# Two id rows spread by TensorE, table halves first on their queue, and high parts of four tables in halves

## The chip, the cores and the metric

The kernel runs on one core of one Trainium2 chip. The metric is the device time of one execution in microseconds (us), as the median of several runs.

## What is computed

The reference is the tower of a recommendation model for 512 samples: 26 embedding rows are looked up by id and put beside the dense features, all pairs of the 27 vectors are multiplied, and three layers follow.

```python
e = jnp.stack([tbl_0[ids[:, 0]], ..., tbl_25[ids[:, 25]]], axis=1)       # 512 x 26 x 128
combined = jnp.concatenate([dense_features[:, None, :], e], axis=1)      # 512 x 27 x 128
interactions = jnp.einsum('bnd,bmd->bnm', combined, combined)
z = jnp.concatenate([dense_features, interactions[:, _TRIU_I, _TRIU_J]], axis=1)
h = jnp.concatenate([z, r_dense_features], axis=1)
h = jnp.maximum(h @ W_top1 + b_top1, 0.0)                                # 607 -> 512
h = jnp.maximum(h @ W_top2 + b_top2, 0.0)                                # 512 -> 256
y = h @ W_top3
```

## The kernel before, in words

Twelve fields with tables of 1000 rows (`HOT`, here numbered 0 to 11 as s) aren't gathered but multiplied. Such a table lies in SBUF as 128 partitions by C = 8 chunks by 128 columns. For each chunk c a one-hot matrix (rows of the chunk by 512 samples) is made, and TensorE multiplies table chunk by one-hot matrix. To keep the precision a table is split in a high part (`table_hi`, a copy by ScalarE that rounds to fp32r) and a low part (`table_lo`, the difference, by VectorE); each chunk so takes two matmuls of 512 columns per field, `hot` (L586), high at L600 and low at L602. The fourteen other fields are fetched by 56 indirect DMAs from GpSimd's queue (L343), 14 for each of four tiles of 128 samples, by the ids in `ids_i`; TensorE turns the fetched rows (`turn`, L569) in groups of four or two fields.

Fields go in six pairs. For a pair one instruction makes both one-hot matrices of a chunk by comparing the ids with the row number (`one_hots_made`, VectorE, L365, 128x1024). The ids stand in `ids_bc`, where each of the 128 partitions holds the ids of all samples, so they are copied to all partitions by a broadcasting DMA (`load_hot_ids`, L253). The last chunk of each pair (the last two of pair 0) is made by ScalarE instead, with a square (`squared`, L459, into `square`, shown as h) and a Relu (`hot_last`, L469).

All engines are programmed by hand, and the order in which each works is the order of its code:

- **SyncE's queue** (L290): `ids_i` (L299), then the first halves of tables 0 and 1 (L302, 256 KB each, semaphores `half_landed`), their second halves (L304), table 2 (L296), the ids of fields 2 and 3 (L311), then table after table, each waiting for the landing of the one three before it, and from table 5 on for the low parts that free its buffer. Behind them come dense features and weights.
- **ScalarE** (L443): it issues the broadcast of ids 0 and 1 (L444), loads its activation table and tries a Square (L446), then makes the high parts of tables 0 and 1 in halves (L499, L502), then square, Relu, high part of table 2 (`high_part`, L493), square, Relu, high part of table 3, and so on.
- **VectorE** (L349): the row numbers (L351), then one-hot matrices, with the low parts (`low_part`, L377) put between them by `LOW_BEHIND`: two behind chunk 0, two behind chunk 2, and so on. The low part of table 0 or 1 goes in four pieces of 128x256.
- **TensorE** (L568): 12 matmuls of a 128x128 identity (L675, `WARM`), then `hot` for c = 0 to 7, of field 0 and field 1 in turn, then the next pair, with the turns of gathered groups between them (`BEHIND`).

The order of the first two chunks on VectorE matters to what follows: one-hot of chunk 0, low part of table 0, low part of table 1 (which waits for the high part of table 1's first half), one-hot of chunk 1. After the pairs come the products of all vectors of a sample (`gram_products`, L622), which go through a DRAM scratch into `pairs`, and the layers (`layer`, L652, L663, L669).

Of the kernel before, what the change touches and what calls it, by code (L numbers as in the profile page):

```python
# [11 lines left out]
ACT = mybir.ActivationFunctionType  # L12

P = 128
# [22 lines left out]
def dlrm_tower(nc, ids, hot_ids, dense, hot_tables, tables, w1_in, w2_in, vec_in, scratch, out):  # L37
# [3 lines left out]
    T = B // P  # L41
    COLD = cold_fields(F)
    S = len(HOT)
    C = -(-tables[HOT[0]].shape[0] // P)
# [43 lines left out]
    PARTS = [4, 4] + [2] * (S - 2)  # L88
# [8 lines left out]
    LEAD = 4  # L97

    HALVES = 2

    WARM = 12

    IDS_FIRST = (2, 4, S)
# [3 lines left out]
    with ExitStack() as ctx:  # L107
        def sb(name, shape, dt):
            return ctx.enter_context(nc.sbuf_tensor(name, shape, dt))

        def ps(name, shape, dt):
            return ctx.enter_context(nc.psum_tensor(name, shape, dt))

        def sem(name):
            return ctx.enter_context(nc.semaphore(name))

        ids_i = sb("ids_i", [P, T, F], I32)
        ids_bc = sb("ids_bc", [P, S, B], I16)
        ident = sb("ident", [P, P], F32)
# [4 lines left out]
        table = sb("table", [P, TABLES, C, D], F32)  # L124
        table_hi = sb("table_hi", [P, SPLITS, C, D], F32R)
        table_lo = sb("table_lo", [P, SPLITS, C, D], F32R)
        one_hot = sb("one_hot", [P, C, 2, B], F32R)
# [8 lines left out]
        h2 = sb("h2", [P, 2, O2, P], F32)  # L136
        y = sb("y", [1, P, T], F32)

        turned = [ps(f"turned{i}", [P, 4, P], F32) for i in range(2)]
        gram = [ps(f"gram{i}", [P, 4 * P], F32) for i in range(GANGS)]  # L140
        acc = [ps(f"acc{i}", [P, B], F32) for i in range(2)]

        ids_landed = sem("ids_landed")
        hot_ids_landed = [sem(f"hot_ids_landed{i}") for i in range(len(IDS_FIRST))]
        table_landed = [sem(f"table_landed{s}") for s in range(S)]
# [3 lines left out]
        rest_landed = sem("rest_landed")  # L149
        group_landed = [[sem(f"group_landed{t}_{j}") for j in range(NG)] for t in range(T)]  # L150
        ident_zero = sem("ident_zero")
        ident_ready = sem("ident_ready")
        iota_ready = sem("iota_ready")
        rows_ready = sem("rows_ready")
        tried = sem("tried")
        hi_ready = sem("hi_ready")
# [96 lines left out]
        def load_hot_ids(queue, i):  # L253

            a, b = (0, *IDS_FIRST)[i:i + 2]
            src = hot_ids[a:b, :].rearrange("(o s) b -> o s b", o=1).to_broadcast([P, b - a, B])
            queue.dma_start(ids_bc[:, a:b, :], src).then_inc(hot_ids_landed[i], 16)
# [32 lines left out]
        @block.sync  # L290
        def _(sp):
            def load_table(s):
                if s >= TABLES:

                    sp.wait_ge(lo_ready, low_at[s - TABLES, PARTS[s - TABLES] - 1])
                sp.dma_start(table[:, s % TABLES, :, :],  # L296
                             hot_tables[:, s * C:(s + 1) * C, :]).then_inc(table_landed[s], 16)

            sp.dma_start(ids_i[:], ids.rearrange("(p t) f -> p t f", t=T)).then_inc(ids_landed, 16)  # L299
            half = C // HALVES  # L300
            for s in (0, 1):
                sp.dma_start(table[:, s, 0:half, :], hot_tables[:, s * C:s * C + half, :]).then_inc(half_landed[s], 16)  # L302
            for s in (0, 1):
                sp.dma_start(table[:, s, half:C, :], hot_tables[:, s * C + half:s * C + C, :]).then_inc(table_landed[s], 16)  # L304
            for s in range(2, S):
                if s >= AHEAD:

                    sp.wait_ge(table_landed[s - AHEAD], 16)
                load_table(s)
                if s == 2:  # L310
                    load_hot_ids(sp, 1)  # L311
                if s == 3:
                    load_hot_ids(sp, 2)
                if s == 5:
                    sp.dma_start(dense_t[:], dense).then_inc(dense_landed, 16)
            sp.dma_start(w1[:], w1_in).then_inc(w1_landed, 16)
            sp.dma_start(w2[:], w2_in).then_inc(rest_landed, 16)
            sp.dma_start(vec[:], vec_in).then_inc(rest_landed, 16)

            for t in range(T):  # L320
                write(sp, t, (0, 1))
                repack(sp, t, (0, 1) if t == T - 1 else range(REPACKS))

            sp.wait_ge(acc_kept, len(layers))
            sp.dma_start(out.rearrange("(a b) o -> a (b o)", a=1),
                         y[:].rearrange("a p t -> a (p t)")).then_inc(out_written, 16)
            sp.wait_ge(out_written, 16)
# [21 lines left out]
        def _(dve):  # L349
            dve.wait_ge(iota_ready, 1)  # L350
            nc.vector.tensor_copy(row_of[:], row_of_i[:]).then_inc(rows_ready, 1)  # L351
            dve.wait_ge(rows_ready, 1)

            def ids_there(s):

                if s in (0, *IDS_FIRST):
                    dve.wait_ge(hot_ids_landed[(0, *IDS_FIRST).index(s)], 16)

            def one_hots_made(p, c, h):
# [6 lines left out]
                                        None, ALU.is_equal).then_inc(hot_dve, 1)  # L366

            def low_part(s, i):
                if s < 2:
                    dve.wait_ge(hi_ready, i * HALVES // PARTS[s] * 2 + s + 1)  # L370
                elif i == 0:
                    dve.wait_ge(hi_ready, s + 3)
                    if s >= SPLITS:

                        dve.wait_ge(hot_used, used_at[s - SPLITS, C - 1, None])
                cs = slice(i * C // PARTS[s], (i + 1) * C // PARTS[s])
                nc.vector.tensor_tensor(table_lo[:, s % SPLITS, cs, :], table[:, s % TABLES, cs, :],  # L377
                                        table_hi[:, s % SPLITS, cs, :], ALU.subtract).then_inc(lo_ready, 1)
# [62 lines left out]

        @block.scalar
        def _(act):  # L443
            load_hot_ids(act, 0)  # L444
            act.wait_ge(ident_ready, 1)
            nc.scalar.activation(square[:, 0, 0:1], ident[:, 0:1], ACT.Square).then_inc(tried, 1)  # L446
            act.wait_ge(tried, 1)

            def squared(s, h=None, c=C - 1):

                n = act_at[s, c, h]
                if n == 1:
                    act.wait_ge(rows_ready, 1)
                if not h and s in (0, *IDS_FIRST):
                    act.wait_ge(hot_ids_landed[(0, *IDS_FIRST).index(s)], 16)
                if n > 1:

                    act.wait_ge(hot_act, n - 1)
                nc.scalar.activation(square[:, :, hot_columns(s, h)], ids_bc[:, s:s + 2, hot_samples(h)],  # L459
                                     ACT.Square, scale=-1.0, bias=row_of[:, c:c + 1]).then_inc(hot_square, 1)  # L460
# [27 lines left out]
            def high_part(s):  # L488
                act.wait_ge(table_landed[s], 16)
                if s >= SPLITS:  # L490

                    act.wait_ge(hot_used, used_at[s - SPLITS, C - 1, None])
                nc.scalar.activation(table_hi[:, s % SPLITS, :, :], table[:, s % TABLES, :, :],  # L493
                                     ACT.Copy).then_inc(hi_ready, 1)

            half = C // HALVES
            for s in (0, 1):
# [4 lines left out]
                nc.scalar.activation(table_hi[:, s, half:C, :], table[:, s, half:C, :], ACT.Copy).then_inc(hi_ready, 1)  # L502
            squared(0, c=C - 2)
            hot_last(0, c=C - 2)
            high_part(2)
            squared(0)
            hot_last(0)
            high_part(3)
            squared(2)
            keep_hot(0)  # L510
            keep_hot(1)
# [56 lines left out]
        def _(pe):  # L568
# [17 lines left out]
            def hot(s, c, h):  # L586
                if c == 0 and s >= 4:

                    pe.wait_ge(hot_kept, kept_at[(s, 0) if h else (s - 4, None)])
                if s < 2 and c % (C // HALVES) == 0:  # L590
                    pe.wait_ge(hi_ready, c * HALVES // C * 2 + s + 1)
                elif c == 0 and not h:
                    pe.wait_ge(hi_ready, s + 3)
                first = s // 2 * 2
                if (first, c, h) in act_at:
                    pe.wait_ge(hot_act, act_at[first, c, h])
                else:
                    pe.wait_ge(hot_dve, made_at[first, c, h])
                picked = one_of_hots(s, c, h)
                nc.tensor.matmul(hot_bank(s, h), table_hi[:, s % SPLITS, c, :], picked, start=(c == 0), stop=False)  # L600
                pe.wait_ge(lo_ready, low_at[s, c * PARTS[s] // C])
                nc.tensor.matmul(hot_bank(s, h), table_lo[:, s % SPLITS, c, :], picked,  # L602
                                 start=False, stop=(c == C - 1)).then_inc(hot_used, 1)
# [67 lines left out]
                last.then_inc(acc_ready, 1)  # L671

            pe.wait_ge(ident_ready, 1)
            for _ in range(WARM):
                nc.tensor.matmul(acc[0][:, 0:P], ident[:], ident[:], start=True, stop=True)  # L675
            for s, c, h in picks:
                if h == 1:
                    break
# [76 lines left out]
```

## Time and profile before

| | |
|---|---|
| median of 3 runs | 107.13 us (106.82 to 107.31) |
| the profiled execution's own time | 107.33 us |
| its span in the trace | 105.5 us |
| TensorE matmul busy | 99.8 us, 95% of the span |
| VectorE, ScalarE busy | 64.5 us, 42.9 us |
| DMA | 16.41 MB, mean 155 GB/s |

The profiled execution is 1.8 us longer than its span, since the span begins with the first instruction seen and ends with the last; differences in the span are taken to be differences in the time. Times in the trace count from the start of the span. An instruction that overlaps its follower is given with its full latency, so that a matmul of 512 columns is shown with 0.39 us where the next one starts 0.23 us after it.

### The profile page before, as it was taken

How to read it: one execution, taken by the hardware profiler on the slowest of the kernel's cores; microseconds unless marked ns; L12 is line 12 of the kernel's file. 1: busy time of each engine (PE TensorE's matmuls, PEld its weight loads, DVE VectorE, ACT ScalarE, POOL GpSimd, SP SyncE). 2: the span in 40 equal slices, each digit the busy share in tenths (PEclk: the TensorE clock that was granted, in tenths of full speed). 3: DMA queues.
4: the chain of work that ended last, by engine and by line, in shares of the span. 5: the costliest groups of instructions: out<-in, count | busy, mean ns of one | idle time of the engine just before them, and what ended most of it. 6: DMA issues, size and time to landing. Idle time of an engine off the chain costs nothing.

```text
span 105.5 us, 3587 instructions
## 1 busy us (share of the span) xinstructions
PE 99.8 (95%) x1568; PEld 88.3 (84%) x1568; DVE 64.5 (61%) x129; ACT 42.9 (41%) x70; POOL 58.8 (56%) x63
## 2 busy tenths in 40 slices
PE   4968999999999999999999999999999998989992
PEld 4945688878888889999999999998989977988890
DVE  1059999999999998997284212833253742222442
ACT  5059998987928918999121121010100010100000
POOL 3177877777777787778777777777771000000000
PEclk9999999999999999999999999999999999999999
DMA  1999999983864996211112752642144300152000
GB/s 40 246 384 329 363 391 377 328 315 110 272 222 87 398 384 221 62 37 47 53 56 54 221 117 61 208 126 62 51 136 138 68 6 0 23 157 68 0 0 1
DMA packets 8241, 16.41 MB, mean 155 GB/s; under 512 B 4257, under 2 KB 4257, under 8 KB 7970
## 3 DMA queue, kind: packets, MB, share of 16 engines
q1 hardware_dynamic: 5776, 11.35, 31.4%
q0 software_dynamic: 1792, 3.67, 12.5%
q10 hardware_dynamic: 658, 1.16, 3.4%
q8 instruction: 12, 0.20, 0.7%
q14 instruction: 3, 0.02, 0.1%
HBM read 14.41 MB, written 1.77 MB: 153 GB/s over the span
## 4 chain that ended last, share of the span: by engine, by line
PE 83%; DMA 10%; DVE 2%; issue 1%; ACTq 1%; SPq 1%; ACT 1%
PE gram L622 16%; PE acc L600 11%; PE turned L600 11%; PE acc L602 11%; PE turned L602 10%; PE acc L652 6%; PE acc L663 6%; DMA table<-in_hot 5%; PE turned L583 3%; PE gram L583 3%; PE acc L633 2%; DMA scratch<-gram_s 2%; DMA pairs<-scratch 2%; PE acc L669 2%; PE turned L652 2%; PE gram L652 1%
## 5 line engine op out<-in xcount | busy, mean ns | idle before, releaser
L343 POOL DMA_INDIRECT rows<-in_tbl,ids_i x56 | 58.0, 1035 | 20.2 <-issue 16.8
L365 DVE TENSOR_SCALAR one_hot<-ids_bc,row_of 128x512 fp32r<-128x512 int16 (+1 forms) x55 | 33.1, 631 | 5.0 <-DMA ids_bc<-in_hot_ids 4.1
L600 PE MATMUL turned<-one_hot,table_hi 128*128 128x512 f32 (+1 forms) x64 | 21.3, 352 | 1.2 <-ACT table_hi L499 0.8
L600 PE MATMUL acc<-one_hot,table_hi 128*128 128x512 f32 (+1 forms) x64 | 20.8, 345 | 0.0
L602 PE MATMUL turned<-one_hot,table_lo 128*128 128x512 f32 (+1 forms) x64 | 20.6, 340 | 0.0
L602 PE MATMUL acc<-one_hot,table_lo 128*128 128x512 f32 (+1 forms) x64 | 20.3, 336 | 0.0
L622 PE MATMUL gram<-vecs_t 128*27 128x27 f32 x1024 | 17.1, 227 | 0.5 <-issue 0.5
L377 DVE TENSOR_TENSOR table_lo<-table,table_hi 128x512 fp32r<-128x512 f32 (+1 forms) x28 | 16.7, 602 | 1.2 <-ACT table_hi L499 0.9
L622 PEld LDWEIGHTS gram<-vecs_t 128*27 128x27 f32 x1024 | 15.8, 150 | 2.0 <-issue 0.6
L553 ACT ACTIVATE gram_s<-gram 128x216 f32<-128x216 f32 x8 | 2.8, 352 | 31.1 <-PE gram L622 27.4
L600 PEld LDWEIGHTS turned<-one_hot,table_hi 128*128 128x128 f32 x64 | 12.1, 189 | 3.8 <-ACT table_hi L499 1.3
L414 DVE TENSOR_SCALAR h<-acc,vec 128x128 f32<-128x128 f32 x20 | 7.0, 351 | 13.4 <-PE acc L652 7.8
L602 PEld LDWEIGHTS turned<-one_hot,table_lo 128*128 128x128 f32 x64 | 12.1, 189 | 1.6 <-DVE table_lo L377 0.5
L600 PEld LDWEIGHTS acc<-one_hot,table_hi 128*128 128x128 f32 x64 | 12.1, 189 | 1.3
L602 PEld LDWEIGHTS acc<-one_hot,table_lo 128*128 128x128 f32 x64 | 12.1, 190 | 1.2
L429 DVE COPY gram_s<-gram 128x216 f32<-128x216 f32 x8 | 3.1, 383 | 15.5 <-PE gram L622 15.5
L652 PE MATMUL acc<-pairs,w 117*128 117x128 f32 x72 | 10.3, 276 | 0.4 <-issue 0.4
L493 ACT ACTIVATE table_hi<-table 128x1024 fp32r<-128x1024 f32 x10 | 10.2, 1050 | 0.3 <-DMA table<-in_hot 0.3
L652 PEld LDWEIGHTS acc<-pairs,w 117*128 117x128 f32 x72 | 9.1, 191 | 0.5 <-issue 0.5
L459 ACT ACTIVATE h<-ids_bc,row_of 128x1024 f32<-128x1024 int16 (+1 forms) x9 | 8.7, 963 | 0.0
L663 PE MATMUL acc<-h,w 128*128 128x128 f32 x64 | 8.4, 279 | 0.0
L469 ACT ACTIVATE one_hot<-h 128x1024 fp32r<-128x1024 f32 (+1 forms) x9 | 7.8, 870 | 0.1
(40 smaller groups left out, 79.0 us busy)
## 6 DMA issues: line engine op xcount, KB each, us to landing
table<-in_hot SPq DMA_DIRECT2D x10, 512.0 KB, 5.5
w<-in_W_top SPq DMA_DIRECT2D x1, 1280.0 KB, 7.7
table<-in_hot SPq DMA_DIRECT2D x4, 256.0 KB, 5.5
ids_bc<-in_hot_ids SPq DMA_DIRECT2D x1, 1024.0 KB, 7.8
rows<-in_tbl,ids_i POOLq DMA_INDIRECT x56, 4.2
scratch<-gram_s SPq DMA_DIRECT2D x8, 108.0 KB, 2.1
scratch<-gram_s ACTq DMA_DIRECT2D x8, 108.0 KB, 2.5
pairs<-scratch SPq DMA_DIRECT2D x4, 156.0 KB
```

The lines of the kernel that those rows point to most:

```text
L343: pool.indirect_dma_start(rows[:, t % RINGS, COLD.index(f), :], None, tables[f], bass.IndirectOffsetOnAxis(ap=ids_i[:, t, f:f + 1].bitcast ...
L365: nc.vector.tensor_scalar(two_of_hots(2 * p, c, h), ids_bc[:, 2 * p:2 * p + 2, hot_samples(h)], row_of[:, c:c + 1], None, ALU.is_equal).th ...
L377: nc.vector.tensor_tensor(table_lo[:, s % SPLITS, cs, :], table[:, s % TABLES, cs, :], table_hi[:, s % SPLITS, cs, :], ALU.subtract).then_ ...
L414: last = nc.vector.tensor_scalar(to[:, t % 2, o, :], layer_bank(kind, t, o), vec[:, bias:bias + 1], 0.0, ALU.add, ALU.max)
L459: nc.scalar.activation(square[:, :, hot_columns(s, h)], ids_bc[:, s:s + 2, hot_samples(h)], ACT.Square, scale=-1.0, bias=row_of[:, c:c + 1 ...
L469: nc.scalar.activation(two_of_hots(s, c, h), square[:, :, hot_columns(s, h)], ACT.Relu, scale=-1.0, bias=1.0).then_inc(hot_act, 1)
L493: nc.scalar.activation(table_hi[:, s % SPLITS, :, :], table[:, s % TABLES, :, :], ACT.Copy).then_inc(hi_ready, 1)
L600: nc.tensor.matmul(hot_bank(s, h), table_hi[:, s % SPLITS, c, :], picked, start=(c == 0), stop=False)
L602: nc.tensor.matmul(hot_bank(s, h), table_lo[:, s % SPLITS, c, :], picked, start=False, stop=(c == C - 1)).then_inc(hot_used, 1)
L622: last = nc.tensor.matmul(gram[k][G * s:G * s + N, i * N:i * N + N], one, one, start=True, stop=True)
L652: last = nc.tensor.matmul(bank, w1[0:R, 2 + c, oc], pairs[:, t % 2, :, c * G:c * G + G], start=False, stop=(c == 2))
L663: last = nc.tensor.matmul(bank, w2[:, c, oc], h1[:, t % 2, c, :], start=(c == 0), stop=(c == O1 - 1))
```

## The change

1. The ids of fields 0 and 1 are no longer copied to 128 partitions by a DMA of 256 KB. A DMA of 2x512 int16 lands in two partitions of `ids_bc` (L467 of the changed kernel). VectorE casts them to fp32r (L370). `chosen`, a 2 x 2 x 128 matrix that is 1 where the first two indices agree, is made from the identity (L367). TensorE multiplies `chosen` by the ids, one matmul of 512 columns per field (L711), which puts row s of the ids in all 128 partitions of the PSUM tile `acc[s]`. ScalarE copies field 0 from there to `ids_bc` (L473), VectorE field 1 (L372), and both wait for both before the first use.
2. `ids_i` goes from the head of SyncE's queue to ScalarE's queue, behind the two rows. So the halves of tables 0 and 1 lead SyncE's queue.
3. The high parts of tables 2 and 3 are made in halves too, and behind both squares and Relus of pair 0.
4. The identity matmuls go from 12 to 4 before the two spreading matmuls and 4 behind them, in a PSUM tile `gram[0]`.

```diff
@@ tiles
+        first_ids = ids_bc[0:2, 0, :]
+        first_ids_f = one_hot[0:2, C - 1, 0, :]
+        chosen = one_hot[0:2, C - 1, 1, 0:2 * P].rearrange("k (s p) -> k s p", s=2)
@@ sync
-            sp.dma_start(ids_i[:], ids.rearrange("(p t) f -> p t f", t=T)).then_inc(ids_landed, 16)
             half = C // HALVES
@@ vector
             dve.wait_ge(rows_ready, 1)
+            dve.wait_ge(ident_ready, 1)
+            nc.vector.tensor_copy(chosen, ident[0:2, 0:2].rearrange("k (s o) -> k s o", o=1).to_broadcast([2, 2, P])
+                                  ).then_inc(chosen_ready, 1)
+            dve.wait_ge(hot_ids_landed[0], 16)
+            nc.vector.tensor_copy(first_ids_f, first_ids).then_inc(first_ids_ready, 1)
+            dve.wait_ge(ids_spread, 2)
+            nc.vector.tensor_copy(ids_bc[:, 1, :], acc[1][:]).then_inc(ids_kept_dve, 1)
@@ vector, ids_there
-                if s in (0, *IDS_FIRST):
+                if s == 0:
+                    dve.wait_ge(ids_kept_act, 1)
+                    dve.wait_ge(ids_kept_dve, 1)
+                if s in IDS_FIRST:
@@ scalar
-            load_hot_ids(act, 0)
+            act.dma_start(first_ids, hot_ids[0:2, :]).then_inc(hot_ids_landed[0], 16)
+            act.dma_start(ids_i[:], ids.rearrange("(p t) f -> p t f", t=T)).then_inc(ids_landed, 16)
             act.wait_ge(ident_ready, 1)
             nc.scalar.activation(square[:, 0, 0:1], ident[:, 0:1], ACT.Square).then_inc(tried, 1)
             act.wait_ge(tried, 1)
+            act.wait_ge(ids_spread, 1)
+            nc.scalar.activation(ids_bc[:, 0, :], acc[0][:], ACT.Copy).then_inc(ids_kept_act, 1)
@@ scalar
             squared(0, c=C - 2)
             hot_last(0, c=C - 2)
-            high_part(2)
             squared(0)
             hot_last(0)
-            high_part(3)
+            for i in range(HALVES):
+                for s in (2, 3):
+                    act.wait_ge(table_landed[s], 16)
+                    nc.scalar.activation(table_hi[:, s, i * half:(i + 1) * half, :], table[:, s, i * half:(i + 1) * half, :],
+                                         ACT.Copy).then_inc(hi_ready, 1)
@@ tensor
             pe.wait_ge(ident_ready, 1)
-            for _ in range(WARM):
-                nc.tensor.matmul(acc[0][:, 0:P], ident[:], ident[:], start=True, stop=True)
+            for _ in range(WARM // 3):
+                nc.tensor.matmul(gram[0][:, 0:P], ident[:], ident[:], start=True, stop=True)
+            pe.wait_ge(chosen_ready, 1)
+            pe.wait_ge(first_ids_ready, 1)
+            for s in (0, 1):
+                nc.tensor.matmul(acc[s][:], chosen[:, s, :], first_ids_f, start=True, stop=True).then_inc(ids_spread, 1)
+            for _ in range(WARM // 3):
+                nc.tensor.matmul(gram[0][:, 0:P], ident[:], ident[:], start=True, stop=True)
```

The waits on `hi_ready` (L370 and L591 before) are renumbered for the four tables in halves.

VectorE's first instructions before, with the semaphores that each waits for (`hot_ids_landed0` is the landing of the ids, `hi_ready` counts high parts):

```order
L351 CAST row_of<-row_of_i 128x8 [waits iota_ready]
L365 TENSOR_SCALAR one_hot<-ids_bc,row_of 128x1024 [waits hot_ids_landed0,rows_ready]
L377 TENSOR_TENSOR table_lo<-table,table_hi 128x256 [waits hi_ready] x2
L365 TENSOR_SCALAR one_hot<-ids_bc,row_of 128x1024 x2
L377 TENSOR_TENSOR table_lo<-table,table_hi 128x256 [waits hi_ready] x2
```

VectorE's first instructions in the changed kernel:

```order
L364 CAST row_of<-row_of_i 128x8 [waits iota_ready]
L367 CAST one_hot<-ident 2x256 [waits ident_ready,rows_ready]
L370 CAST one_hot<-ids_bc 2x512 [waits hot_ids_landed0]
L372 CAST ids_bc<-acc 128x512 [waits ids_spread]
L388 TENSOR_SCALAR one_hot<-ids_bc,row_of 128x1024 [waits ids_kept_dve,ids_kept_act]
L400 TENSOR_TENSOR table_lo<-table,table_hi 128x256 [waits hi_ready] x2
L388 TENSOR_SCALAR one_hot<-ids_bc,row_of 128x1024 x2
```

Three casts stand ahead of the first one-hot matrix, and the rest follows in the old order.

ScalarE from its first DMA to the square of pair 1 in the changed kernel (before, the two 128x1024 high parts stood each behind one Relu, with `table_landed2` and `table_landed3`):

```order
L467 DMA ids_bc<-in_hot_ids 2x512
L468 DMA ids_i<-in_ids 128x104
L470 ACT_TABLE_LOAD
L470 ACTIVATE h<-ident 128x1 [waits ident_ready]
L473 ACTIVATE ids_bc<-acc 128x512 [waits ids_spread,tried]
L528 ACTIVATE table_hi<-table 128x512 [waits half_landed0]
...
L498 ACTIVATE one_hot<-h 128x1024 [waits hot_square]
L539 ACTIVATE table_hi<-table 128x512 [waits table_landed2]
L539 ACTIVATE table_hi<-table 128x512 [waits table_landed3]
L539 ACTIVATE table_hi<-table 128x512 [waits table_landed2]
L539 ACTIVATE table_hi<-table 128x512 [waits table_landed3]
```

A second DMA is issued ahead of the activation table, one copy out of PSUM stands ahead of the first high part, and four half high parts stand in a row.

## Rows read from the trace of the kernel before

**Rows 1.** The page: TensorE's granted clock in 40 slices, 9 is full

```profile
PEclk9999999999999999999999999999999999999999
```

**Rows 2.** What TensorE waited for, 0 to 68 us: us in total, times, longest

```profile
PE turned L600 <- ACT table_hi L499: 0.8, 1, 0.8
PE turned L600 <- DVE one_hot L365: 0.4, 1, 0.4
```

**Rows 3.** The chain of waits, followed back from 16 us: start us, us, what

```profile
1.19 0.43 SPq L302
...
1.67 5.36 DMA table<-in_hot
...
7.05 0.64 ACT table_hi L499
...
7.71 0.42 DVE table_lo L377
8.14 0.88 DVE one_hot L365
...
9.06 0.50 PE turned L600
```

**Rows 4.** VectorE's and ScalarE's timelines: start us, us, instruction, [idle before <-releaser]

```profile
1.15 0.28 DVE L351 CAST row_of<-row_of_i 128x8 f32<-128x8 int32 x1 [1.15 <-POOL row_of_i L332]
5.50 0.92 DVE L365 TENSOR_SCALAR one_hot<-ids_bc,row_of 128x1024 fp32r<-128x1024 int16 x1 [4.08 <-DMA ids_bc<-in_hot_ids]
...
15.51 0.68 DVE L377 TENSOR_TENSOR table_lo<-table,table_hi 128x512 fp32r<-128x512 f32 x1
...
67.48 0.69 DVE L420 COPY vecs_t<-turned 128x512 f32<-128x512 f32 x1
...
6.15 0.63 ACT L499 ACTIVATE table_hi<-table 128x512 fp32r<-128x512 f32 x1 [3.47 <-DMA table<-in_hot]
...
11.01 1.04 ACT L493 ACTIVATE table_hi<-table 128x1024 fp32r<-128x1024 f32 x1
```

**Rows 5.** DMA issues at 0.7 us and the page's row of the scratch: KB, us to landing

```profile
ids_bc<-in_hot_ids ACTq DMA_DIRECT2D x1, 256.0 KB, 4.7
ids_i<-in_ids SPq DMA_DIRECT2D x1, 52.0 KB, 3.8
...
scratch<-gram_s SPq DMA_DIRECT2D x8, 108.0 KB, 2.1
```

**Rows 6.** DMA queues, 0 to 3 us: packets, MB, share of the 16 engines

```profile
q10 hardware_dynamic: 66, 0.13, 15.2%
q1 hardware_dynamic: 105, 0.04, 14.7%
```

**Rows 7.** Stretches of 1 us: busy of each engine, granted clock, DMA share, GB/s

```profile
1.00:2.00 1.00, 0.55 (x2) 0.55 (x3) 0.28 (x1) 0.82 (x1) 0.40 (x2) 1.00 0.21 29
2.00:3.00 1.00, 1.00 (x7) 1.00 (x6) 0.00 (x0) 0.67 (x2) 0.00 (x0) 1.00 0.69 146
3.00:4.00 1.00, 1.00 (x7) 1.00 (x7) 0.00 (x0) 0.00 (x0) 0.00 (x0) 1.00 0.84 154
4.00:5.00 1.00, 1.00 (x7) 1.00 (x7) 0.00 (x0) 0.00 (x0) 0.16 (x1) 1.00 0.95 322
```

**Rows 8.** SyncE's waits and the last DMA's issue, at the end of the span

```profile
SPq L107 <- DMA out_y<-y: 0.9, 1, 0.9
...
103.98 0.24 SPq L325 DMA_DIRECT2D out_y<-y  x1
```

**Rows 9.** The identity matmuls (L675) alone, in stretches of 0.5 us

```profile
2.00:2.50 0.50, 0.50 (x5) 0.50 (x4) 1.00 0.43 114
5.00:5.50 0.50, 0.50 (x7) 0.50 (x6) 1.00 1.02 361
```

**Rows 10.** TensorE's timeline: a turn of gathered rows

```profile
41.71 0.60 PE L583 MATMUL gram<-ident,rows 128*128 128x128 f32 x4
```

**Rows 11.** The gather issued at 32.98 us, and its us to landing

```profile
rows<-in_tbl,ids_i POOLq DMA_INDIRECT x1, 7.4
```

More of the change, by code:

```diff
@@ L99, in dlrm_tower @@
     HALVES = 2
+    IN_HALVES = 4
+    highs = [(s, i) for p in range(IN_HALVES // 2) for i in range(HALVES) for s in (2 * p, 2 * p + 1)]
+    highs += [(s, None) for s in range(IN_HALVES, S)]
+    hi_at = {u: n + 1 for n, u in enumerate(highs)}
     WARM = 12
@@ L151, in dlrm_tower @@
         ident_zero = sem("ident_zero")
+        chosen_ready = sem("chosen_ready")
+        first_ids_ready = sem("first_ids_ready")
+        ids_spread = sem("ids_spread")
+        ids_kept_act = sem("ids_kept_act")
+        ids_kept_dve = sem("ids_kept_dve")
         ident_ready = sem("ident_ready")
@@ L368, in low_part @@
             def low_part(s, i):
-                if s < 2:
-                    dve.wait_ge(hi_ready, i * HALVES // PARTS[s] * 2 + s + 1)
+                if s < IN_HALVES:
+                    dve.wait_ge(hi_ready, hi_at[s, i * HALVES // PARTS[s]])
                 elif i == 0:
-                    dve.wait_ge(hi_ready, s + 3)
+                    dve.wait_ge(hi_ready, hi_at[s, None])
                     if s >= SPLITS:
@@ L453, in squared @@
                     act.wait_ge(rows_ready, 1)
-                if not h and s in (0, *IDS_FIRST):
+                if n == 1:
+                    act.wait_ge(ids_kept_act, 1)
+                    act.wait_ge(ids_kept_dve, 1)
+                if not h and s in IDS_FIRST:
                     act.wait_ge(hot_ids_landed[(0, *IDS_FIRST).index(s)], 16)
@@ L589, in hot @@
                     pe.wait_ge(hot_kept, kept_at[(s, 0) if h else (s - 4, None)])
[L590 to L593, printed above, removed]
+                if s < IN_HALVES and c % (C // HALVES) == 0:
+                    pe.wait_ge(hi_ready, hi_at[s, c * HALVES // C])
+                elif c == 0 and not h and s >= IN_HALVES:
+                    pe.wait_ge(hi_ready, hi_at[s, None])
                 first = s // 2 * 2
```

## The prediction

> **What bounds the kernel now.** I read the page first. TensorE is busy for 99.8 of 105.5 us, and the row of the granted clock shows full speed in all slices [rows 1]. So time can come only from before TensorE's stream begins, from gaps in it, or from the tail. The waits of TensorE up to 68 us are few [rows 2]: 0.8 us for the first high part, 0.4 us for a one-hot matrix. In the timeline the second one ends at 9.06 us, and from there to 91 us the gaps add up to about half a microsecond. Whatever brings the matmul at 9.06 us (field 0, chunk 1) forward should bring the end forward by as much, if nothing behind it becomes late.
>
> The chain of waits tells what that matmul waited for [rows 3]: SyncE's issue of the first half of table 1 (to 1.62 us), its flight to 7.03, the high part on ScalarE (0.64), the low part on VectorE (0.42), the one-hot matrix of chunk 1, which stands behind that low part in VectorE's order (0.88), and small steps between. From the landing L of that half table it is 9.06 - 7.03 = 2.03 us to the matmul. The one-hot matrix of chunk 0 was not in this chain, though it waited 4.08 us for the broadcast ids: it ran from 5.50 to 6.42, and VectorE then waited for the high part [rows 4].
>
> **Table path.** Three things change for the half table. (a) `ids_i` leaves SyncE's queue, so each issue comes one slot earlier: 1.19 - 0.74 = 0.45 us (the slot of `ids_i` begins at 0.74, that of the first half at 1.19 [rows 3]). (b) The broadcast of 256 KB is gone. In the first 3 us its queue (q10) took 15.2% of 16 engines for 66 packets [rows 6], 0.456 us of all engines, so 128 packets, one per partition, cost 0.88 us. A half table is as large: 0.88 too. (c) `ids_i` still flies, from the other queue: q1's 105 packets took 14.7% of 3 us, so 128 take 0.54 us.
>
> In such microseconds of all engines, the half table 1 had ahead of it and with it 0.54 + 0.88 + 0.88 + 0.88 = 3.18. The shares of the stretches [rows 7] add up to 0.21 + 0.69 + 0.84 = 1.74 at 4.0 us, and the engines are nearly full afterwards (0.95 in the next), so 3.18 is reached at about 5.5 us and the landing is noticed 1.53 us later. For half table 0 the same count is 2.30, reached at 4.6; plus 1.53 that is 6.13, and ScalarE began with it at 6.15 [rows 4]. The model thus fits two landings with one lag. After the change the half table 1 needs 0.88 + 0.88 + 0.54 (if `ids_i` interleaves with it) = 2.30 and should land at 6.13 if the engines fill up no sooner than before. Bounds: only the issue slot counts, L = 7.03 - 0.45 = 6.58; slot and broadcast both count in full, L = 5.70. I take **6.13**, for the model met the other landing. Chunk 1 could start at 6.13 + 2.03 = 8.16.
>
> The Trainium skill (DMA: Bandwidth & Descriptors, "Issuing engines are not separate DMA queues") says that DMAs of several engines end on the same 16 engines and interleave, and that another issuer saves only issue time. By that `ids_i` on ScalarE's queue is no relief, and only (a) and the bytes of (b) are; the count above charges `ids_i` in full, and the trace shows both queues on the engines at once [rows 6].
>
> **Id path.** Let T be the landing of the two rows, issued at 0.75 us by ScalarE. The trace has no such load. Nearest from below: the last DMA, 2 KB, is issued at 103.98 with nothing beside it, and the wait behind its issue of 0.24 us is 0.9 [rows 8], so about 1.15 us; T = 1.9. From above: `ids_i`, 128 short packets beside others at the same moment, took 3.8 [rows 5]; T = 4.55. Between them lies the scratch row, 108 KB in 2.1 us [rows 5]. I take 2.1, since two packets can't wait long behind others but the engines are starting up: **T = 2.85**. From T on:
> - cast of 2x512 on VectorE: between 0.28 (128x8) and 0.69 (128x512 from PSUM) [rows 4], say 0.40, and 0.1 for handing over;
> - two matmuls of 512 columns: one is shown with 0.50 us [rows 3], and at the half clock of the start the second comes some 0.45 later: 0.95;
> - VectorE's copy of field 1 from PSUM, 0.69 [rows 4], and 0.1 for two handings-over. ScalarE's copy of field 0 (0.63, as its 128x512 high part [rows 4]) runs beside it and begins a matmul earlier;
> - one-hot of chunk 0, 0.92 [rows 4]; two low parts, 0.84; one-hot of chunk 1, 0.88; 0.1 between [rows 3].
>
> That is T + 4.98, so 7.83, under the 8.16 of the table path by 0.3. The ids path becomes the later one if T is over 3.18, and gives everything back at T = 4.08.
>
> **The rest, at nothing.** TensorE's identity matmuls end at about 3.2 us (4 of them are 8 passes at some 0.22 us), before the ids are there. ScalarE's second issue moves its activation table 0.4 us, to end at 2.9; its copy follows at about 3.9 and ends before half table 0 lands (about 5.2); without that cover it would cost at most its 0.63. Four half high parts cost 4 x 0.63 against two whole ones at 1.04 [rows 4], 0.44 us more of ScalarE, and come later in its order; it reaches the first at about 12.3, ends the second at 13.6, and the low part of table 3 needs that at about 14.6 (15.51 before [rows 4], less the shift). The landing of table 3 also moves forward, as its issue waits for table 0. GpSimd's gathers start some 0.45 later, since `ids_i` is issued 0.45 later. The tightest is the one of 32.98 us: it took 7.4 us to land [rows 11], at 40.4, and is turned at 41.71 [rows 10]. 1.3 us of slack against 0.9 + 0.45 is nothing left; but its flight was long because 1.8 MB of weights were issued just ahead of it, at 32.9, and these move forward with the stream. I cost it at nothing and keep it as a rival.
>
> **Sum.** Chunk 1 starts at 8.16 instead of 9.06: -0.90 us. The profiled execution took 107.33, so 106.43; it stands 0.2 over the median of 107.13, and against that median the forecast is **106.2 us**.
>
> **Rivals.**
> - *Half of the gain is lost.* Either the bytes of the broadcast never delayed the half table (L = 6.58, -0.45), or a gather is late and TensorE waits some 0.4 us at a turn. For it: the engines are not full before 4 us [rows 7], so fewer bytes need not mean an earlier landing; against it: the one lag that fits both landings. 106.7 us.
> - *The ids take the place of the table.* Two rows on cold engines land as late as `ids_i` did, T = 3.9 to 4.55: -0.2 to +0.45 us, 106.9 to 107.6. For it: nothing of SyncE's or ScalarE's first issues landed before 4.5 us. Against it: 2 packets instead of 128.
> - *The other side: TensorE's clock.* Before, the identity matmuls ran without a gap from 1.45 us; 4 to 5 of them are counted per half microsecond at first and 7 from 5.0 to 5.5 [rows 9]. The granted clock is given as full throughout, but the pace says 1.2 GHz up to about 5.2 and 2.4 GHz after it. Now there is a gap before the two spreading matmuls and another before chunk 0. If the rise is then counted from chunk 1's start, it comes 3.75 us after 8.16, at 11.9, and the matmuls run at half pace till then: half of 3.75, some 1.9 us lost, net +1.0: **108.1 us**. It decides against the change as soon as the rise comes after 8.16 + 2 x 0.9 = 9.96. Against it: the old stream had gaps of 0.8 and 0.4 us and kept its pace.
>
> The Trainium skill (TensorE: Matmul & The Clock Gate, Part 1) has the array start at half clock and sustained activity release it. By that rule this rival's place is right, and the gap behind the first four identity matmuls is the risk; no row here shows a start with a gap in it.
>
> **Chances.** Forecast 0.66 (105.7 to 106.6), half of the gain 0.14, ids late 0.11, clock or an unseen stall 0.09. A measurement of this kernel can tell about 0.5%, 0.54 us, from no change. The forecast counts as faster but for its edge, half of the gain as the same mostly, ids late as the same, the clock as slower: 0.68, 0.22, 0.10. The range goes from 105.6 (L = 5.70 and T below 2.5: -1.3 us, with 0.2 for the spread of the runs) to 107.4; the clock and the worst of the late ids lie outside.
>
> **What would show it.** Chain up to 16 us: half table 1 issued by about 1.6, landing near 6.1, high part, low part, one-hot of chunk 1, first matmul of chunk 1 near 8.2, and no ids in it. The two rows land at about 2.9. TensorE's later waits stay under 0.5 us in sum, with none on gathered rows, and the end comes by as much sooner as chunk 1. I'm wrong if VectorE's cast of the ids starts after 3.2, if the half table lands later than 6.5, if the first matmuls of the stream come 0.45 us apart after 8.2, or if the gain at chunk 1 is gone by the end of the span.

## The result and the profile after

The changed kernel takes 106.41 us in the median (before: 107.13), a ratio of 0.9927 with a 95% interval of 0.9905 to 0.9948: 0.78 us less, 0.56 to 1.02. The forecast was 106.2. Ratios leave out executions more than 1.5% above the fastest of the same kernel, so they aren't exactly the ratios of the medians. The profiled execution took 106.36 us (before: 107.33), its span is 104.5 us (before: 105.5). So the size is nearly right. The way to it isn't: three terms were wrong, and two of them cancelled by luck.

The chain of waits of the changed kernel, followed back from 16 us (start us, us, what), the counterpart of [rows 3]:

```profile
1.11 0.30 POOL ident L347
...
1.46 2.08 PE gram L707 x8
3.53 1.15 PE acc L711 x2
4.68 2.01 PE gram L713 x8
6.68 0.49 PE turned L632
7.18 0.43 PE turned L634
7.61 0.43 PE turned L632
8.03 0.43 PE turned L634
8.46 0.43 PE turned L632
...
9.31 0.43 PE turned L632
9.74 0.29 PE turned L634
10.03 0.23 PE turned L632
```

No DMA, no ScalarE and no VectorE is in it. TensorE works without a pause from 1.46 us and is itself what the stream waits for. Its steps of 0.43 us for 512 columns are those of 1.2 GHz, the 0.23 us from 10.03 on those of 2.4 GHz. The chain lets a matmul begin where the one before it ends. In the timeline chunk 1 (the fifth matmul of the stream, 8.46 in the chain) begins at 8.26, against 9.06 before and 8.16 forecast. Before, the pace had doubled at about 5.2 us [rows 9]; now it does at about 9.7.

What TensorE didn't wait for shows in VectorE's, ScalarE's and GpSimd's timelines (compare [rows 4]):

```profile
2.48 0.41 DVE L370 CAST one_hot<-ids_bc 2x512 fp32r<-2x512 int16 x1 [0.69 <-DMA ids_bc<-in_hot_ids]
4.72 0.69 DVE L372 CAST ids_bc<-acc 128x512 int16<-128x512 f32 x1 [1.82 <-PE acc L711]
5.51 0.75 DVE L388 TENSOR_SCALAR one_hot<-ids_bc,row_of 128x1024 fp32r<-128x1024 int16 x1
6.18 0.75 DVE L400 TENSOR_TENSOR table_lo<-table,table_hi 128x256 fp32r<-128x256 f32 x2
6.85 1.41 DVE L388 TENSOR_SCALAR one_hot<-ids_bc,row_of 128x1024 fp32r<-128x1024 int16 x2
...
4.85 1.14 ACT L528 ACTIVATE table_hi<-table 128x512 fp32r<-128x512 f32 x2
...
4.64 1.10 POOL L356 DMA_INDIRECT rows<-in_tbl,ids_i  x1 [3.24 <-DMA ids_i<-in_ids]
```

The first two high parts run back to back without a wait: both half tables were there. The one-hot matrix of chunk 1 is made by about 7.6, and TensorE takes it 0.7 us later. The DMA issues at 0.7 us and at 1.2 us (KB, us to landing; the second is the first half of table 1) say how early the tables were:

```profile
table<-in_hot SPq DMA_DIRECT2D x1, 256.0 KB, 2.7
...
table<-in_hot SPq DMA_DIRECT2D x1, 256.0 KB, 3.0
```

Half table 0 lands at 0.74 + 2.7 = 3.4 and half table 1 at some 1.2 + 3.0 = 4.2 us, 2.8 us sooner than before. I had allowed 0.9, and 1.3 at most.

The lead over the kernel before isn't the same all along. TensorE's timeline, the first matmuls of chunks 1 and 2 now, and of chunks 2 and 4 before:

```profile
8.26 0.63 PE L632 MATMUL turned<-one_hot,table_hi 128*128 128x512 f32 x1
...
9.87 0.39 PE L632 MATMUL turned<-one_hot,table_hi 128*128 128x512 f32 x1
```

```profile
10.11 0.40 PE L600 MATMUL turned<-one_hot,table_hi 128*128 128x512 f32 x1
...
12.14 0.47 PE L600 MATMUL turned<-one_hot,table_hi 128*128 128x512 f32 x1
```

It is 0.80 us at chunk 1, and the half pace leaves 0.24 of it at chunk 2. Then the kernel before loses time: VectorE finishes the one-hot matrices of its chunks 3 and 4 at 10.99 and 11.99, and TensorE takes them at 11.05 and 12.14, with steps of up to 0.34 us instead of 0.23. These stalls are too short for the list of waits. At pair 1 the lead is 0.58 us (15.33 against 15.91), and this lasts: the first turn of gathered rows begins at 18.97 (19.55 before), the first products at 49.96 (50.54). The two profiled executions differ by 0.97 in the end. The rest comes from a pause of TensorE in the trace of before, without a releaser, which isn't in this one; the chain of waits of before has it at 88.56 us:

```profile
88.23 0.33 PE gram L622 x12
88.56 0.48 issue
89.04 1.86 PE gram L622 x79
```

Such pauses of 0.2 to 0.5 us come and go in the traces below, with either kind of kernel, so I count them as chance. Behind it the tail gives nothing more: `pairs` lands 2.60 us after its issue, 2.23 before.

### The profile page after: what moved, and what is told of

It reads as the page before. It is cut to its first block, busy times and chain, and to the rows that moved or that the text cites. A ratio compares the mean times of both kernels' runs of the same rounds, so it can differ in the third digit from the quotient of the medians.

```text
span 104.5 us, 3584 instructions
## 1 busy us (share of the span) xinstructions
PE 100.1 (96%) x1562; PEld 89.4 (85%) x1562; DVE 65.4 (63%) x132; ACT 43.5 (42%) x73; POOL 58.9 (56%) x63
## 4 chain that ended last, share of the span: by engine, by line
PE 90%; DMA 5%; DVE 1%; ACTq 1%; POOL 1%; issue 1%; POOLq 0%
PE gram L654 16%; PE turned L632 12%; PE turned L634 11%; PE acc L632 11%; PE acc L634 11%; PE acc L684 6%; PE acc L695 6%; PE turned L615 3%; PE gram L615 3%; DMA pairs<-scratch 2%; PE acc L665 2%; DMA scratch<-gram_s 2%; PE gram L707 2%; PE acc L701 2%; PE gram L713 2%; PE turned L684 2%
## 5 line engine op out<-in xcount | busy, mean ns | idle before, releaser
L632 PE MATMUL turned<-one_hot,table_hi 128*128 128x512 f32 (+1 forms) x64 | 21.8, 360 | 0.0
L634 PE MATMUL turned<-one_hot,table_lo 128*128 128x512 f32 (+1 forms) x64 | 21.1, 349 | 0.0
L632 PEld LDWEIGHTS turned<-one_hot,table_hi 128*128 128x128 f32 x64 | 12.7, 199 | 1.4
L634 PEld LDWEIGHTS turned<-one_hot,table_lo 128*128 128x128 f32 x64 | 12.6, 198 | 1.4
L522 ACT ACTIVATE table_hi<-table 128x1024 fp32r<-128x1024 f32 x8 | 8.1, 1052 | 0.0
```

## The experiments

All ratios are to the kernel before, with 95% intervals, from runs on the same chip. As places of the stream I read where the first turn and the first products begin.

**The changed kernel once more**, without an edit.

> The changed kernel once more, for a second look at where TensorE's pace doubles. In its first trace the pace doubled at 9.7 us (before: 5.2), and chunk 1 began at 8.46 at half pace. If the late rise comes from what the changed kernel does on TensorE (chance theory false), it lies again between 8.5 and 10 us; if it falls by chance from execution to execution, it may lie anywhere from 4.5 to 10 us, and the span then differs by up to 1.5 us. Ratio to before 0.993, as recorded.

Measured: 0.9919 (0.9884 to 0.9953). The pace doubles between 8.7 and 9.0 us, the first turn begins at 18.56. So the late rise is no accident of one execution, but its place moves by a microsecond. In TensorE's timeline (a matmul of 512 columns shows 0.63 at the low clock and 0.39 at the high one):

```profile
8.25 0.63 PE L632 MATMUL turned<-one_hot,table_hi 128*128 128x512 f32 x1
8.68 0.48 PE L634 MATMUL turned<-one_hot,table_lo 128*128 128x512 f32 x1
9.00 0.39 PE L632 MATMUL turned<-one_hot,table_hi 128*128 128x512 f32 x1
```

**Spreading matmuls of 128 rows.**

```diff
-        chosen = one_hot[0:2, C - 1, 1, 0:2 * P].rearrange("k (s p) -> k s p", s=2)
+        all_rows_f = one_hot[:, C - 1, 0, :]
+        chosen = one_hot[:, C - 1, 1, 0:2 * P].rearrange("k (s p) -> k s p", s=2)
...
-            nc.vector.tensor_copy(chosen, ident[0:2, 0:2] ... [2, 2, P])
+            nc.vector.tensor_copy(chosen, ident[:, 0:2] ... [P, 2, P])
+            nc.vector.tensor_copy(all_rows_f, ident[:, 0:1].to_broadcast([P, B])).then_inc(rows_filled, 1)
...
-                nc.tensor.matmul(acc[s][:], chosen[:, s, :], first_ids_f, ...)
+                nc.tensor.matmul(acc[s][:], chosen[:, s, :], all_rows_f, ...)
```

> The two spreading matmuls read all 128 partitions (126 rows multiplied by zero) instead of 2; same columns, same order, same output. Theory A (a matmul with 2 rows doesn't count as work for TensorE's clock): the pace doubles near 5 to 6 us instead of 9.7, chunk 1 begins near 7.7 and the span falls by 0.9 to 1.3 us against the changed kernel (ratio to before about 0.983). Theory B (the rise depends on something else, the gap or chance): no difference, ratio 0.993.

Measured: 0.9871 (0.9838 to 0.9904). TensorE's timeline:

```profile
3.18 1.20 PE L715 MATMUL acc<-one_hot 128*128 128x512 f32 x2
4.18 1.91 PE L717 MATMUL gram<-ident 128*128 128x128 f32 x8
6.11 0.75 PE L636 MATMUL turned<-one_hot,table_hi 128*128 128x512 f32 x1
6.68 0.42 PE L638 MATMUL turned<-one_hot,table_lo 128*128 128x512 f32 x1
6.94 0.39 PE L636 MATMUL turned<-one_hot,table_hi 128*128 128x512 f32 x1
7.17 0.40 PE L638 MATMUL turned<-one_hot,table_lo 128*128 128x512 f32 x1
7.40 0.45 PE L636 MATMUL turned<-one_hot,table_hi 128*128 128x512 f32 x1
```

The pace doubles at about 6.7 us, chunk 1 begins at 7.40, right behind its one-hot matrix, and the first turn at 17.85: 1.70 sooner than before, 1.12 sooner than in the changed kernel. The two spreading matmuls are shorter too: they begin 0.28 us sooner behind the same identity matmuls (3.46 with 2 rows) and step by 0.5 instead of 0.58 us. But only part of it arrives at the end. At the first products the lead is 1.31, and the gathers are now late, as TensorE's waits say (us in total, times, longest):

```profile
PE turned L688 <- DMA pairs<-scratch: 1.0, 1, 1.0
PE gram L619 <- DMA rows<-in_tbl,ids_i: 0.2, 1, 0.2
```

**The same once more.**

> The spreading matmuls of 128 rows once more, for a second look at the pace and the ratio. Theory A: the pace doubles between 5 and 7.5 us again, chunk 1 begins near 7.4, ratio 0.984 to 0.990. Chance: the pace doubles anywhere up to 10 us.

Measured: 0.9881 (0.9840 to 0.9923); the pace doubles at about 6.6, chunk 1 begins at 7.36, the first turn at 17.82, again with 0.2 us of waiting for rows. The two ratios with 128 rows average 0.9876, the two with 2 rows 0.9923. Single intervals touch, but the repeats agree, and the first turns lie at 17.85 and 17.82 against 18.97 and 18.56. So the rows are worth 1.12 us there in the first pair of traces, 0.74 in the second, and about 0.5 us of the whole time.

**Two rows in the warm-up of the kernel before**, to see the effect without the rest of the change.

```diff
-                nc.tensor.matmul(acc[0][:, 0:P], ident[:], ident[:], start=True, stop=True)
+                nc.tensor.matmul(acc[0][:, 0:P], ident[0:2, :], ident[0:2, :], start=True, stop=True)
```

> The kernel before, with its 12 identity matmuls reading 2 partitions instead of 128; same columns, count and place, nothing reads their result. Theory A (matmuls of 2 rows don't bring the clock up): the pace doubles no earlier than about 9 us, chunks 0 to 2 run at half pace and the kernel is 0.9 to 2 us slower than before, ratio 1.008 to 1.02. Theory B (chance, or any busy TensorE does it): the pace doubles at 5 to 6 us again, ratio 1.000.

Measured: 1.0116 (1.0070 to 1.0162). TensorE's timeline (in the trace of before the same matmuls with 128 rows took 4.57 us in all, their pace is in [rows 9]):

```profile
1.45 5.48 PE L675 MATMUL acc<-ident 2*128 2x128 f32 x24 [1.45 <-POOL ident L334]
6.86 0.80 PE L600 MATMUL turned<-one_hot,table_hi 128*128 128x512 f32 x1
...
10.87 0.63 PE L602 MATMUL turned<-one_hot,table_lo 128*128 128x512 f32 x1
11.29 0.43 PE L600 MATMUL turned<-one_hot,table_hi 128*128 128x512 f32 x1
11.56 0.39 PE L602 MATMUL turned<-one_hot,table_lo 128*128 128x512 f32 x1
```

TensorE is as busy as before and stays at the low pace to 11.3 us. Over all traces: behind identity and spreading matmuls of 128 rows the pace doubled by 7.2 us at the latest (before, and six experiments, one of which lost it again behind a gap, below); wherever some of them had 2 rows (seven traces) it doubled between 8.8 and 11.3. That decides against chance and against a gap, since TensorE has no gap in any of the seven. The 126 added rows are zeros, so it isn't the values that count. How many rows are enough was not tried.

**Only the move of `ids_i`**, with the broadcast left as it was.

```diff
@@ sync
-            sp.dma_start(ids_i[:], ids.rearrange("(p t) f -> p t f", t=T)).then_inc(ids_landed, 16)
@@ scalar
             load_hot_ids(act, 0)
+            act.dma_start(ids_i[:], ids.rearrange("(p t) f -> p t f", t=T)).then_inc(ids_landed, 16)
```

> The kernel before with one edit: the DMA of ids_i goes to ScalarE's queue behind the broadcast of ids 0 and 1. By the model of engine shares half table 1 gains nothing in bytes, only what the order gives: it lands 0 to 0.45 us earlier, ratio 0.996 to 1.000. If the small packets of ids_i at the queue's head were what made the start slow (the rival: the changed kernel's half tables landed after 2.7 us and not after 5), it lands at 5.5 or sooner and the ratio is 0.990 to 0.994, bound then by the broadcast ids at about 5.4.

Measured: 1.0213 (1.0161 to 1.0266), outside both expectations. The ids land late: the first one-hot matrix begins at 6.88 (5.50 before), and the half tables lose instead of gaining (first high part at 6.69, before 6.15; second at 7.82, before 7.05). Why all of them land later isn't shown. VectorE's timeline, the granted clock in 40 slices of 2.7 us, and TensorE's waits:

```profile
6.88 0.75 DVE L364 TENSOR_SCALAR one_hot<-ids_bc,row_of 128x1024 fp32r<-128x1024 int16 x1 [5.46 <-DMA ids_bc<-in_hot_ids]
...
PEclk9996699999999999999999999999999999999999
...
PE turned L600 <- DVE one_hot L364: 1.4, 1, 1.4
PE gram L583 <- DMA rows<-in_tbl,ids_i: 0.3, 1, 0.3
```

TensorE waits 1.4 us for the one-hot matrix, and then the granted clock itself falls in the fourth and fifth slice (8.1 to 13.4 us): the pace drops to the low level near 9 us and comes back at 12.4. This is the clock rival of the prediction, here with a gap before it. How much of the 2.1% it makes isn't shown: three of the six executions have a mean granted clock of 0.984, three of 1.000, and they take 109.4 to 109.9 us and 108.9 to 110.4 us. So (a), the slot gained on SyncE's queue, brings no sooner landing while the broadcast flies.

**The changed kernel with `ids_i` back at the head of SyncE's queue** (the lines of the last diff the other way round).

> The changed kernel, but ids_i back at the head of SyncE's queue. If the broadcast's removal made the half tables early, they still land at about 4.5 to 5 us (0.5 later than in the changed kernel), TensorE at half pace hides it, and the ratio to before stays 0.993. If the place of ids_i made it, half table 1 lands near 6.1 and chunk 1 begins at 8.2 or later: ratio 0.995 to 1.0.

Measured: 0.9910 (0.9872 to 0.9948), as the changed kernel. VectorE makes the same one-hot matrices at the same times (5.51, 6.85), and `ids_i` is there so early that the gathers start at 2.96 us instead of 4.64. What made the start fast is the missing broadcast, not the order on SyncE's queue. The pace doubled at 10.5 in this trace, and the first turn is at 19.30; the ratio doesn't follow that one execution.

**The high parts of tables 2 and 3 whole**, where they were before.

> The changed kernel without its third part: the high parts of tables 2 and 3 whole, each behind a Relu, as before. If part 3 is worth nothing (my prediction), ratio to before stays 0.992 and TensorE shows no wait at pair 1. If the sooner start needs it, TensorE or VectorE waits for the high part of table 3 at pair 1's first chunk (about 14.5 to 15.5 us) and the ratio rises to 0.995 or more.

Measured: 0.9922 (0.9892 to 0.9953), first turn at 18.63, no wait of TensorE at pair 1. Part 3 is worth nothing that can be measured here.

**256 KB more on ScalarE's queue**, between the two rows and `ids_i`, once as the old broadcast, once read from 128 different rows (the trace of the second kernel is of its longest execution, 108.96 us).

```diff
+            act.dma_start(spare[:], hot_ids[0:2, :].rearrange("(o s) b -> o s b", o=1).to_broadcast([P, 2, B])).then_inc(spare_landed, 16)
@@ or, in the other kernel
+            act.dma_start(spare[:], dense).then_inc(spare_landed, 16)
```

> The changed kernel with the old broadcast of 256 KB added behind the two rows on ScalarE's queue, into a tile that nobody reads. If a broadcast from two rows slows all that flies beside it (more than its 0.88 us of engine share), half table 1 lands at 6 us or later instead of 4.2, ids_i near 6, the first high parts wait for it, and the ratio to before is 1.00 to 1.02, as in the run with ids_i moved and the broadcast kept. If it costs only its share, half table 1 lands near 5.1, hidden behind the id path and the half pace, ratio 0.992 to 0.995.

> The same place, but 256 KB that are read from 128 different rows (a second copy of the dense features). If it is the bytes, it acts as the extra broadcast does. If it is the broadcast's reading the same two rows 128 times, the half tables land about 0.9 us later than in the changed kernel (5.1) and no more, ratio 0.992 to 0.995.

Measured: 1.0168 (1.0111 to 1.0225) with the broadcast, 1.0067 (1.0027 to 1.0107) with the plain load. The issue of the first half of table 1 (KB, us to landing) and ScalarE's and GpSimd's timelines, with the broadcast:

```profile
table<-in_hot SPq DMA_DIRECT2D x1, 256.0 KB, 4.2
...
7.63 0.63 ACT L534 ACTIVATE table_hi<-table 128x512 fp32r<-128x512 f32 x1 [1.54 <-DMA table<-in_hot]
...
8.20 1.70 POOL L358 DMA_INDIRECT rows<-in_tbl,ids_i  x1 [6.81 <-DMA ids_i<-in_ids]
...
PE gram L618 <- DMA rows<-in_tbl,ids_i: 1.4, 2, 1.1
```

and the same issue with the plain load:

```profile
table<-in_hot SPq DMA_DIRECT2D x1, 256.0 KB, 3.5
```

Half table 1 takes 3.0 us with nothing more, 3.5 beside a plain load, 4.2 beside the broadcast: the same bytes cost it 0.5 or 1.2 us. Between 4 and 5 us all engines together moved 338 GB/s with the plain load and 152 with the broadcast, at nearly the same busy share. So a broadcast from two rows costs more than its bytes. Both expectations for half table 1 missed: it landed at 5.4 (6 or 5.1 expected) and at 4.7 (5.1). Neither reached its 7.03 us of before, and the first high parts weren't late. The added broadcast, issued 0.6 us later than the old one, brings back 1.2 of the 2.4 us of flight that were gained; where the rest lies is open. What made both kernels slow is in the main `ids_i` behind the extra load: the gathers start at 8.2 and 8.0 us instead of 4.6, and TensorE waits for rows or for what hangs on them, up to 1.4 us. The rival of the late gather is real; it needs a delay of some 3 us, not 0.45.

**`ids_i` first, with 128 rows**, and then the same with **2 identity matmuls ahead of the spreading ones and 6 behind**.

> Spreading matmuls of 128 rows, and ids_i at the head of SyncE's queue, where it landed at about 3 us instead of 4.6. If the gathers took back part of what full rows gained (the wait for rows at 42.5 us), that wait is gone and the ratio falls from 0.987 to about 0.983; chunk 1 still begins near 7.4. If the half tables become late by that slot (second halves at 7.5), VectorE waits at chunk 2 and the ratio is 0.987 or above.

> As the run before it, with 2 identity matmuls ahead of the spreading ones instead of 4, and 6 behind. The ids were ready at 2.5 us and TensorE held them up to 3.2. If the id path sets chunk 1, it comes 0.5 to 0.7 us sooner, near 6.8, ratio about 0.977 to 0.98. If the landing of the half tables or TensorE's clock sets it, nothing is gained over the run before it.

Measured: 0.9924 (0.9893 to 0.9955) and 0.9894 (0.9851 to 0.9936). The wait for rows is gone in both, but tables are late: with `ids_i` first the high part of the second half waits for its landing (ScalarE's timeline of the first kernel), and in the second kernel TensorE stops at pair 1 (its timeline).

```profile
6.53 0.63 ACT L535 ACTIVATE table_hi<-table 128x512 fp32r<-128x512 f32 x1 [0.81 <-DMA table<-in_hot]
```

```profile
15.15 0.50 PE L638 MATMUL acc<-one_hot,table_lo 128*128 128x512 f32 x1 [0.46 <-DVE table_lo L405]
```

The first turn is at 18.32 and 18.24, 0.5 us later than with `ids_i` behind the two rows in the first kernel (17.85), 0.85 in the second (17.39, the next run); the first products at 49.31 and 49.26 are where they were (49.23). Chunk 1 began at 7.61 in the first and at 7.01 in the second: 0.6 us of TensorE's start bought 0.08 at the first turn. With `ids_i` first the 128 rows bring nothing that the ratio shows (0.9924, with 2 rows 0.9910), though the first products come 0.98 us sooner in the trace (49.31 against 50.29).

**2 ahead and 6 behind, with `ids_i` on ScalarE's queue.**

> Spreading matmuls of 128 rows, 2 identity matmuls ahead and 6 behind, ids_i on ScalarE's queue. Chunk 1 begins near 6.9 (7.4 with 4 ahead), the half tables' second halves don't wait for ids_i. If TensorE's start still sets the end, ratio about 0.983; if VectorE (one one-hot per us) and the gathers take it back, 0.987 to 0.99, as with 4 ahead.

Measured: 0.9881 (0.9830 to 0.9933), median 105.84 us. Chunk 1 begins at 7.1, the first turn at 17.39, the first products at 48.83, 1.71 us sooner than before. The wait for rows is 0.3 us:

```profile
42.31 0.63 PE L619 MATMUL gram<-ident,rows 128*128 128x128 f32 x4 [0.26 <-DMA rows<-in_tbl,ids_i]
```

The ratio can't be told from that with 4 ahead (0.9871, 0.9881). The three kernels with 128 rows and `ids_i` on ScalarE's queue are the best found: 1.2 to 1.3% faster than before, half a per cent faster than the changed kernel.

## Why the prediction came out right, point by point

- **What bounds the kernel.** Held from pair 1 on: its lead of 0.58 us stood unchanged at the first products 35 us later. It didn't hold for the matmul that I named: chunk 1 came 0.80 us sooner, and 0.22 of that were gone by pair 1. With 128 rows the lead shrank too, from 1.70 us at the first turn to 1.31 at the first products.
- **Table path, L = 6.13.** Failed, and beyond its bounds: it was 4.2. The step that failed is the count of engine shares with one lag of 1.53 us. It fitted two landings, but both were measured beside the broadcast, and took the broadcast's cost to others as 0.88 us. The added broadcast cost half table 1 1.2 us of flight in the changed kernel, and half table 1 flies 5.4 us before and 3.0 without it. That the model met a second landing was no test, since the disturbing load was in both.
- **The rule on issuing engines.** By the Trainium skill (DMA: Bandwidth & Descriptors, "Issuing engines are not separate DMA queues") the move of `ids_i` saves only issue time. The runs agree in so far as it brought nothing: undoing it in the changed kernel changed nothing that can be measured (0.9910 against 0.9927). But alone, beside the broadcast, it cost 2.1%, which the rule doesn't say.
- **Id path, T = 2.85 and T + 4.98 = 7.83.** T was too late (VectorE cast the rows at 2.48, in the repeat at 2.09), and it didn't matter. "TensorE's identity matmuls end at about 3.2 us, before the ids are there" was wrong: they held the ids up to 3.53. The spreading matmuls took 1.15 instead of 0.95. The one-hot matrix of chunk 1 was due at 7.8 and came at about 7.6.
- **The clock rival.** It happened in half. The pace doubled at 9.7 us, and I had put the point at which the change loses at 9.96. The gap I named as its cause wasn't there; in the runs it was the spreading matmuls' 2 rows. I had taken their duration into account and nothing else of their shape. One of my signs of being wrong was there, matmuls 0.43 us apart after 8.2. Without it the table path's surprise would have given 1.7 us at the first turn, as with 128 rows. So one term that was too small by 0.8 us (tables and ids: 1.7 instead of 0.9) met one of 1.1 us that I had at nothing (0.43 us a matmul instead of 0.23 at the stream's start), and the sum was 0.6. In the repeats the second term was 0.7. That the two nearly cancelled is luck.
- **The rest at nothing.** Right for the high parts in halves. For the gathers the sign was wrong: they began 0.2 sooner, since `ids_i` no longer flew beside the broadcast, and no wait appeared; it appears as soon as the stream leads by 1.7 us.
- **Half of the gain is lost.** At the first turn this is about what the trace shows, 0.58 us, though by neither of the two ways that I gave; the measured 0.78 (0.56 to 1.02) holds both this and the forecast.

Open stays how the rest of the gain with 128 rows is lost. VectorE's copy of the last products begins at 89.79 and 89.53 us in the two traces with 128 rows, at 89.92 and 89.55 in the two with 2 rows, and at 90.93 before. Of the 0.73 and 0.36 us between them at the first products 0.13 and 0.02 are left. In the second trace with 128 rows a chance pause of 0.36 us covers this, in the first no wait that the profile lists does. From there to the layer that needs these products it takes 6.4 to 6.6 us with either (6.3 before). So the half per cent rests on the ratios; the ends of these traces don't show it. No run was made for it.

## What to carry to other kernels

Measure a load's price to its neighbours with the load taken out or doubled, not by its share of the engines while it flies; the broadcast of two rows at the start of this kernel was worth replacing. When a small matmul stands in the warm-up, try it with all 128 rows, filled up with zeros: here it cost TensorE nothing, and VectorE one copy of 0.42 us in idle time. And when the first inputs come sooner, look at TensorE's pace first: the stream may start at the low clock and give half of the lead back.

## What the runs showed of the hardware

- TensorE kept busy with some matmuls of 2 rows rose to 2.4 GHz between 8.8 and 11.3 us (seven traces), with all matmuls of 128 rows by 7.2 at the latest (seven). Apart from one fall behind a gap, the granted clock of the page showed full speed in all of them; the level has to be read from the steps of equal matmuls.
- A matmul of 2 rows isn't cheaper: the two spreading matmuls of 512 columns step by 0.58 us against 0.50 with 128 rows at the low clock, and it starts 0.28 us later behind one of 128 rows.
- A broadcast of 256 KB from two rows delayed a transfer beside it by 1.2 us, a plain load of the same size by 0.5 (one trace each).
- A load of 2 KB issued at 0.75 us was used at 2.1 to 2.5 us; 52 KB of short rows landed in 1.9 us as the first of their queue without the broadcast, and in 3.8 with the broadcast beside them.
